# Edge ordering and edge counts of a graph network: work moved between VectorE, ScalarE, GpSimd and TensorE

### What is the reference?

```python
edge_index = jnp.stack([src, dst])            # src, dst: 20000 edges among 1250 nodes, dst sorted
x = x + _L0_gnn_ref(_layernorm(x), edge_attr_2, ..., edge_index)
x = x + _L0_ffn_ref(_layernorm(x)[None], ...)[0]
x = x + _L1_gnn_ref(_layernorm(x), edge_index, ...)
x = x + _L1_ffn_ref(_layernorm(x)[None], ...)[0]

# the first graph stage, for each layer k
m = jax.nn.leaky_relu(xl[src2] + xr[dst2] + ea2 @ We[k], SLOPE)
alpha = _segment_softmax(m @ att[k], dst2, n)
out = jax.ops.segment_sum(xl[src2] * alpha[:, None], dst2, num_segments=n) + b_out[k]
# the second: h[src], softmax over dst, segment_sum over dst; it depends on the edges
# only by how many edges lead from each src to each dst
```

### What does the change do?

`BYPE` goes from 56 to 48 columns, so GpSimd scatters 112 columns instead of 104. ScalarE multiplies the first four of the nine fields of each column (`BYACT`), VectorE the other five; a new semaphore `s_pa` lets TensorE wait for ScalarE's part and VectorE wait before it makes a one-hot anew. In the count loop VectorE, and no more ScalarE, copies the transposed one-hots (`Oht`, `eaT`) from PSUM, one half step late, behind the first pair of source one-hots; a new semaphore `s_btd` tells TensorE of it. ScalarE keeps the copy into `RT` and those of the running counts.

```diff
-BYPE = 56
+BYPE = 48
+BYACT = 4
...
+        s_btd = sem("s_btd")
...
+        s_pa = sem("s_pa")
... ScalarE
                 if k == 0:
+                    for c in range(BYPE):
+                        act.wait_ge(s_pm, 2 * c + 1)
+                        if c >= 3:
+                            act.wait_ge(s_pp, c - 2)
+                        for f in range(BYACT):
+                            last = act.activation(m_tile[c % 3][0:EP, f, :], m_hot[c % 2][0:EP], ACT.Identity, scale=m_val[0:EP, f, c:c + 1])
+                        last.then_inc(s_pa, 1)
                     act.wait_ge(s_pp, BYPE)
...
                             act.wait_ge(s_bt, i * 2 + h + 3)
                             act.sem_inc(s_apass, 1)
-                            tb = bank(h, 320).bitcast(BF16)
-                            act.copy(Oht[:, bass.ds((i * 2 + h) * 512, 512)], tb[:, 0:512])
-                            act.copy(eaT[:, bass.ds((i * 2 + h) * P, P)], tb[:, 512:640])
                             act.copy(RT[:, bass.ds((i * 2 + h) * 64 + 1280, 64)], bank(2 + h, 64)).then_inc(s_btc, 1)
... TensorE
                         pe.wait_ge(s_pm, 2 * c + 2)
+                        pe.wait_ge(s_pa, c + 1)
...
                             pe.wait_ge(s_btc, i * 2 + h + 1)
+                            if i * 2 + h >= 2:
+                                pe.wait_ge(s_btd, i * 2 + h - 1)
...
                     pe.wait_ge(s_btc, HALVES + 2)
+                    pe.wait_ge(s_btd, HALVES)
... VectorE
                         hot = m_hot[c % 2][rows]
+                        if c >= 2:
+                            dve.wait_ge(s_pa, c - 1)
                         v.tensor_scalar(hot, m_iota[rows], m_val[rows, 10, c:c + 1], None, ALU.is_equal).then_inc(s_pm, 1)
                         dve.wait_ge(s_pm, 2 * c + 1)
-                        for f in range(FIELDS):
+                        for f in range(BYACT, FIELDS):
                             last = v.tensor_scalar(m_tile[c % 3][rows, f, :], hot, m_val[rows, f, c:c + 1], None, ALU.mult)
                         last.then_inc(s_pm, 1)
...
+                    def keep_turned(i, h):
+                        dve.wait_ge(s_bt, i * 2 + h + 3)
+                        v.tensor_copy(Oht[:, bass.ds((i * 2 + h) * 512, 512)], bank(h, 320).bitcast(BF16)[:, 0:512])
+                        v.tensor_copy(eaT[:, bass.ds((i * 2 + h) * P, P)], bank(h, 320).bitcast(BF16)[:, 512:640]).then_inc(s_btd, 1)
...
                                 last.then_inc(s_soh, 1)
+                                if q == 0 and i + h > 0:
+                                    keep_turned(i - 1 + h, 1 - h)
 
                     for i in range(STEPS):
                         one_hots(i)
+                    keep_turned(STEPS - 1, 1)
```

### What did one profiled run look like?

The page is one execution under the profiler, slowest core; times in us unless marked ns, Lnnn a source line. Parts: engine busy times, 40 slices in busy tenths (PEclk is TensorE's granted clock), DMA queues, the critical chain, the costliest instruction groups (busy, mean ns, idle before and its releaser), DMA issues.

```text
span 3936.9 us, 43910 instructions
## 1 busy us (share of the span) xinstructions
PE 3231.0 (82%) x12863; PEld 1799.0 (46%) x12863; DVE 2359.3 (60%) x5727; ACT 1066.8 (27%) x2501; POOL 903.6 (23%) x1290
## 2 busy tenths in 40 slices
PE   5657599978899977999369999957399947997998
PEld 2224256643466533666324444423266415654444
DVE  5897799976999878999600000033766156633233
ACT  0008534430244401444101111113266005630000
POOL 5710156621566414665020000020000000000000
PEclk9659899998999988999679999978699978996999
DMA  3010144431444314444278888842200011000001
GB/s 79 3 34 1 65 125 133 133 90 46 124 130 131 92 51 120 134 131 114 93 271 320 302 321 301 319 137 82 92 1 17 34 48 54 0 30 25 22 32 37
DMA packets 143703, 420.63 MB, mean 107 GB/s; under 512 B 17569, under 2 KB 22408, under 8 KB 142729
## 3 DMA queue, kind: packets, MB, share of 16 engines
q1 hardware_dynamic: 93385, 262.69, 18.1%
q0 software_dynamic: 49968, 152.19, 14.4%
q10 hardware_dynamic: 144, 3.28, 0.2%
HBM read 387.91 MB, written 30.08 MB: 106 GB/s over the span
## 4 chain that ended last, share of the span: by engine, by line
PE 41%; DVE 10%; issue 5%; ACT 2%; DMA 1%; POOL 1%; DVEq 0%; POOLq 0%; SPq 0%; PEldq 0%; ACTq 0%
PE PS L1164 9%; PE PS L1243 6%; PE PS L1180 5%; PE PS L1029 4%; PE PS L1280 4%; PE PS L1287 4%; DVE RO L1835 3%; PE PS L995 3%; ACT RB L944 2%; PE PS L1253 2%; DVE RB L1860 1%; DVE RO L1822 1%; DVE RO L1854 1%; PE PS L996 1%; PE PS L1138 1%
## 5 line engine op out<-in xcount | busy, mean ns | idle before, releaser
L715 POOL DMA_INDIRECT XRT<-xl_d,idxr x423 | 414.5, 980 | 182.0 <-issue 114.6
L995 PE MATMUL PS<-XRT,RO 128*128 x1584 | 432.4, 382 | 22.2 <-DVE RW L1460 10.8
L1243 PE MATMUL PS<-RA,RB 128*128 128x257 f32 x1600 | 402.1, 396 | 58.5 <-DVE RB L1860 53.9
L1029 PE MATMUL PS<-XRT,RW 128*128 128x257 f32 x1692 | 411.6, 384 | 22.6 <-DVE RA L1497 19.6
L1243 PEld LDWEIGHTS PS<-RA,RB 128*128 128x128 f32 x1600 | 288.7, 191 | 171.7 <-DVE RB L1860 100.5
L1029 PEld LDWEIGHTS PS<-XRT,RW 128*128 128x128 f32 x1692 | 314.6, 190 | 88.7 <-issue 17.0
L1463 DVE SCALAR_TENSOR_TENSOR RW<-RW,RB 128x512 f32<-128x512 f32 x528 | 342.2, 685 | 0.0
L1460 DVE TENSOR_TENSOR RW<-PS,XRT 128x512 f32<-128x512 f32 x423 | 281.3, 686 | 12.4 <-issue 0.4
L1779 DVE TENSOR_TENSOR RA<-XRT,PS 128x512 f32<-128x512 f32 x54 | 37.1, 687 | 413.8 <-ACT XRT L881 413.8
L1497 DVE SCALAR_TENSOR_TENSOR RA<-RA,first,PS 128x514 f32 x264 | 197.3, 747 | 63.4 <-PE PS L1029 63.1
L824 ACT ACTIVATE RW<-RW 128x128 f32<-128x128 f32 x528 | 228.2, 478 | 0.3
(11 more groups left out here) (334 smaller groups left out, 4907.7 us busy)
## 6 DMA issues: line engine op xcount, KB each, us to landing
XRT<-in_L_ffn_w_down SPq DMA_DIRECT2D x27, 2048.0 KB, 12.0
RW<-in_L_ffn_w_gate SPq DMA_DIRECT2D x14, 2048.0 KB, 8.7
RW<-in_L_ffn_w_up SPq DMA_DIRECT2D x14, 2048.0 KB, 13.4
RA<-in_L_ffn_w_gate SPq DMA_DIRECT2D x13, 2048.0 KB, 8.6
RA<-in_L_ffn_w_up SPq DMA_DIRECT2D x13, 2048.0 KB, 13.2
XRT<-m_d SPq DMA_DIRECT2D x16, 640.0 KB, 8.8
RW<-in_L_ffn_W SPq DMA_DIRECT2D x16, 512.0 KB, 4.8
xl_d<-RA SPq DMA_DIRECT2D x6, 1290.0 KB, 6.2
```

Of the source, the lines that this page charges most:

```text
L715: pool.indirect_dma_start(ring[u % (2 * SLOTS)], None, table, bass.IndirectOffsetOnAxis(ap=index, axis=0)).then_inc(s_g[c % SLOTS], 16)
L995: mmul(b, onehots(i, t, 1), xr3f[:, bass.ds(n * (3 * D) + part * D, D)], start=(part == 0), stop=False)
L1029: last = mmul(bank(5 + half, HS), wring[:, t % 4, :], ring[t % (2 * SLOTS)][:, HS * half:HS * half + HS], start=(j == 0), stop=(j == 1))
L1243: last = mmul(bank(4 * (g % 2) + j, C + 1), wts[c % 3][:, j * P:j * P + P], hx4[:, s, h, :], start=(s == 0), stop=(s == NT - 1))
```

### What were the times without the change?

| | |
|---|---|
| time, median of 3 runs | 3940.28 us (3938.8 to 3940.83) |
| the profiled execution | 3938.9 us |
| its span in the profile | 3936.9 us |
| mean granted TensorE clock, of full speed | 0.911 |
| TensorE busy | 3231.0 us (82%) |
| VectorE busy | 2359.3 us (60%) |
| ScalarE busy | 1066.8 us (27%) |
| GpSimd busy | 903.6 us (23%) |

### What did the forecast say?

VectorE was taken to bound the ordering stage, and the TensorE-ScalarE ring to pace the count loop. Savings of 32 and 22 us, together 54, less 2 for waits, gave 3888 us, range 3862 to 3912.

### What happened to the run time?

The kernel now needs 1.5% less time.

The changed kernel takes 3882.24 us (3881.4 to 3884.68) against 3940.26, the medians of four runs each: a ratio of 0.9854, interval 0.984 to 0.9868, or 58 us less. Its profiled execution took 3881.4 us, its span is 3879.6.

What follows compares the result with a forecast made beforehand.

Steps and rivals of the forecast that it cites:

- 32 us from the edge ordering: Ordering stage: with fewer columns and products on VectorE it ends near 241 us instead of 273, 32 us saved.
- 22 from the count loop: Count loop: no engine full, TensorE and ScalarE exchange sets the pace; 38 us leave ScalarE, 22 us saved.
- 2 for waits: Whole kernel: 2 us taken off the summed saving of 54 us for waits.
- GpSimd's addition: Ordering stage: moved to about 218.4 us by eight more scatters, it still holds VectorE's last columns for 12 us.
- The pace before: Ordering stage of the old kernel: VectorE takes 2.21 us a column, so 56 columns end near 273 us.
- ScalarE's products: Ordering stage: four activations a column at 0.48 us, 1.95 us with hand-over; ScalarE becomes the limit, 94 us for 48 columns.
- The way to slower: ScalarE's products over 2.7 us a column and VectorE's PSUM copies stretching the count loop 10 us: 3955 us; slower 0.03.

### Why was the prediction right?

The predicted time was 3888 us and the measured one 3882.24. The prediction added up 32 us from the edge ordering and 22 from the count loop, less 2 for waits; the runs gave 44.3, 15.2 and 2.2. The two large terms were off in opposite ways, and that much of the error cancelled is luck.

**The main cause.** The kernel became faster because VectorE, which limited the edge ordering, does five products a column in place of nine, on fewer columns: 2.29 us a column became 1.50 while GpSimd scattered, and the last products end at 207.5 us in place of 270.0 (12.8 of these 62.5 us are the hold by GpSimd's addition, which the products escape by ending before it begins). With all nine products given back to VectorE the kernel took 3912.22 us, 30 us more, the largest share of the 58. With 56 columns again it took 3886.84 us, 4.6 us more, and with the copies in the count loop given back to ScalarE 3896.98 us, 14.7 us more. The shares do not add up to 58, because columns are worth less when each is cheaper: taking eight away moved the start of the count loop by 14.2 us with nine products on VectorE and by 5.9 us with five.

**The pace before.** The prediction took the column that GpSimd's addition holds, at 204.54 us, for the 32nd, and so 2.21 us a column. Behind it 25 columns follow, at 2.04 us each from 219.44 to 268.34 us, so it is the 31st of 56, and the pace was (204.54 - 135.97) / 30 = 2.29 us. The end of the stage suffered little by it: 273 us against 270.0.

**ScalarE's products: the term that was mis-sized.** The prediction gave one of ScalarE's activations 0.48 us, four of them with the hand-over 1.95 us a column, and made ScalarE the limit. They cost 0.36 us each in a stream (68.6 us for 192; one of them is 430 ns from start to end), 1.43 a column, and ScalarE was not the limit, if only just: VectorE had 1.7 us idle before its 240 products and took 1.50 us a column, while ScalarE was idle for 3.2 us in the stage. With 56 columns again, ScalarE did the last ten columns at 1.35 us each. The row that the prediction started from was the wrong neighbour. It takes scale and bias both from memory, and costs 479 ns at 128 elements; the row beside it in the same trace takes only the bias from memory and costs 391 ns. The new activations take only the scale from there, so the second row was theirs. Of this the Trainium skill says, in "ScalarE: Activation LUTs", section "What ACT_TABLE_LOAD costs", that each pointer operand adds about 93 ns and that activations which follow one another overlap by about as much; the trace agrees, with 88 ns between the two rows and 73 ns between 430 and 357.

**GpSimd's addition: right that it holds VectorE, wrong on the place and the price.** The prediction had it hold the last columns of products for 12 us. The products were done 11 us before it began. VectorE then waited 10.95 us for the table that GpSimd had scattered, a wait that the prediction left out, and the addition held the cast of that table, 7.48 us in place of 0.31. With the addition cut to 8 of 512 columns the cast took 0.31 us again and the kernel 3873.41 us, 8.8 us less. With 56 columns again, the addition did catch the products, as predicted. So the products ended at 207.5 us and not at the predicted 241, but 18.2 us of this went to the table and the held cast, and the stage came out 12 us better than forecast and not 30: that the time is within 6 us of the forecast owes something to luck here too.

**The count loop: the mechanism right, the size off.** The prediction read from a window of 200 us that no engine was full and that the exchange between TensorE and ScalarE set the pace, and that 38 us leave ScalarE, of which 22 would be saved. The loop had ended 48 us before that window did. In the loop itself ScalarE was busy for 89% of the time; after the change it is 84% and VectorE 92%. VectorE's copies from PSUM cost 18.4 us for the wide ones, less than the 26.0 that ScalarE needed, and yet the loop gained 15.2 us only: it went from 168.6 to 153.4 us, and back to 168.0 with the copies given back. What holds the changed loop, the ring of TensorE and ScalarE (ScalarE waits 23.2 us for TensorE's counts, TensorE 16.0 us for ScalarE's copies) or VectorE, was not taken apart.

**The way to slower** that the prediction named did not happen: ScalarE's products would have had to take over 2.7 us a column and took 1.43, and the count loop would have had to grow by 10 us and shrank by 15.2.

### What carries over to other kernels?

When one engine of a stage is relieved, work out when each other chain that must meet it is done, with its end and not its share: here the scatters and the load behind them, which had been done long before they were needed, and a 12 us addition on GpSimd took 18 of 62 us. To price an instruction that is new on an engine, take the row that agrees in where its operands come from, not the one nearest in size. Lay a window on the borders of the loop that it is to describe, or its busy shares are those of something else.

### What did the runs show of the hardware?

A run of GpSimd's instructions held one of VectorE's for all that was left of the run, and not for the length of one of GpSimd's. The addition of the bias is ten instructions of about 1.25 us. In the changed kernel the cast that began in its midst took 7.48 us in place of 0.31, over some six of them. In the kernel before, a single product began within the last scatter and lasted over all ten, to 0.07 us behind the addition's end at 217.59 us; behind it, nine products took 1.67 us together.

```profile
204.54 13.12 DVE L1567 TENSOR_SCALAR RO<-RO 125x176 bf16<-125x176 bf16 x1
```

The Trainium skill has in "SBUF — State Buffer", section "Who interferes with whom", that whichever of VectorE's two-port modes and GpSimd comes first gets the shared ports for its instruction and that the other blocks fully; the trace agrees that it blocks, and shows that VectorE did not get in between two of GpSimd's instructions either.

While GpSimd's scatters ran, VectorE was slowed much less: in the kernel before a column of nine products took 2.29 us beside them and 2.04 us behind the addition, and in the changed kernel with 56 columns again one of five took 1.50 and 1.34 us.

The granted clock of TensorE was not the same in the two kernels. Windows before and after (us, busy us of PE, PEld, DVE, ACT, POOL, then the clock):

```profile
140.00:145.00 5.00, 3.23 (x11) 1.29 (x12) 4.93 (x25) 0.00 (x0) 3.48 (x6) 0.50 0.07 2
...
150.00:200.00 50.00, 32.52 (x110) 12.53 (x108) 49.25 (x241) 0.00 (x0) 38.09 (x40) 0.50 0.08 3
```

```profile
140.00:145.00 5.00, 3.53 (x19) 1.51 (x16) 4.89 (x24) 4.80 (x14) 3.48 (x6) 0.86 0.06 5
...
150.00:200.00 50.00, 28.03 (x170) 13.96 (x167) 48.83 (x235) 47.72 (x135) 38.12 (x40) 1.00 0.08 3
```

The level of 0.50 is 1.2 GHz, that of 1.00 is 2.4. In both kernels TensorE had stood idle for over 12 us before the first column and began at 1.2 GHz. Before, it worked for 1.50 us of every 2.29 and stayed at 1.2 GHz through the stage. After, its first fifteen matmuls followed one another without a gap for 4.10 us, from 137.77 us on, and it rose to 2.4 GHz within the first columns. With all nine products given back to VectorE the window from 136 to 200 us shows 0.53, nearly the lower level again. A column every 1.50 us did not always keep the level: with 56 columns the clock fell back to 0.51 in the window from 160 to 165 us, behind two columns that came 1.72 us apart. TensorE was not slower than VectorE even there: 25 matmuls followed one another in 6.80 us, 1.36 us a column, while VectorE went on at 1.50. At the higher clock it was no limit either: of its idle time in the stage 37.8 us was waiting for VectorE's one-hots, 12.5 of them before its first matmul, and 4.4 us for ScalarE.
